# Graph attention layer on one core: TensorE's edge program written out in full, without its loop

**Profile.** The page is one execution under the profiler, slowest core; times in us unless marked ns, Lnnn a source line. Parts: engine busy times, 40 slices in busy tenths (PEclk is TensorE's granted clock), DMA queues, the critical chain, the costliest instruction groups (busy, mean ns, idle before and its releaser), DMA issues. The chain is left out here.

```text
span 2223.7 us, 96880 instructions
## 1 busy us (share of the span) xinstructions
PE 2031.2 (91%) x36512; PEld 1884.5 (85%) x36512; DVE 1439.0 (65%) x4233; ACT 1486.3 (67%) x2383; POOL 1074.0 (48%) x1500
## 2 busy tenths in 40 slices
PE   7999999999999959989989989988989989889995
PEld 7999999999999958878878877877878878778884
DVE  5777777777777746656656555555656656656663
ACT  5888888888888846655555555555555655645663
POOL 2444444444444444645545545545545545545552
PEclk9999999999999979989999999999999999999997
DMA  6999999999999974545555555555655656656641
GB/s 258 390 396 395 392 397 393 393 396 395 393 394 395 393 266 122 157 145 144 163 159 156 173 165 163 175 169 165 180 170 172 183 166 183 181 161 183 183 146 46
DMA packets 138602, 536.60 MB, mean 241 GB/s; under 512 B 23449, under 2 KB 51771, under 8 KB 138290
## 3 DMA queue, kind: packets, MB, share of 16 engines
q1 hardware_dynamic: 90290, 323.01, 40.8%
q0 software_dynamic: 48000, 208.62, 28.2%
HBM read 325.37 MB, written 232.78 MB: 251 GB/s over the span
## 5 line engine op out<-in xcount | busy, mean ns | idle before, releaser
L230 PE MATMUL psum<-w_res,xT 128*128 128x128 f32 x4704 | 590.4, 275 | 2.1 <-DVE res L283 2.0
L230 PEld LDWEIGHTS psum<-w_res,xT 128*128 128x128 f32 x4704 | 557.2, 192 | 2.5 <-issue 2.2
L283 DVE SCALAR_TENSOR_TENSOR res<-psum,xin 128x768 f32<-128x768 f32 x392 | 375.4, 958 | 180.4 <-PE psum L230 180.4
L258 ACT ACTIVATE junk<-res,negmean 128x768 f32<-128x768 f32 x392 | 367.4, 937 | 90.0 <-POOL negmean L341 89.8
L532 POOL DMA_INDIRECT xd<-in_x_dram,idx x201 | 233.0, 1159 | 354.7 <-DVE res L775 313.6
L341 POOL TENSOR_SCALAR negmean<-part 128x1 f32<-128x1 f32 x392 | 184.1, 470 | 411.7 <-DVE res L283 411.7
L714 ACT COPY aggT<-psum 128x768 f32<-128x768 f32 x201 | 160.8, 800 | 314.0 <-PE psum L578 314.0
L578 PE MATMUL psum<-same,y 128*128 128x128 f32 x2412 | 347.7, 299 | 1.6 <-issue 0.6
L241 PE MATMUL psum<-ident,xin 128*128 128x128 f32 x2352 | 322.0, 273 | 8.3 <-DMA xin<-in_x_dram 8.3
L578 PEld LDWEIGHTS psum<-same,y 128*128 128x128 f32 x2412 | 317.0, 209 | 11.6 <-DVE y L799 1.9
L266 ACT COPY xT<-psum 128x768 f32<-128x768 f32 x392 | 311.8, 795 | 9.0 <-PE psum L241 7.9
(11 more groups left out here) (88 smaller groups left out, 2695.7 us busy)
## 6 DMA issues: line engine op xcount, KB each, us to landing
xin<-in_x_dram SPq DMA_DIRECT2D x196, 768.0 KB, 7.3
out_dram<-res SPq DMA_DIRECT2D x195, 768.0 KB, 5.9
dst_row<-in_dst_rows_dram SPq DMA_DIRECT2D x100, 128.0 KB
apart<-apart_rows SPq DMA_DIRECT2D x402, 3.0 KB
xd<-in_x_dram,idx POOLq DMA_INDIRECT x201, 3.9
out_dram<-res,out_idx POOLq DMA_INDIRECT x201, 5.2
passed_terms<-wmd SPq DMA_DIRECT2D x200, 0.2 KB
xs<-in_x_dram,idx POOLq DMA_INDIRECT x196, 4.8
```

What stands on the lines that cost most here:

```text
L230: last = nc.tensor.matmul(ps[:, c * P:(c + 1) * P], xT[:, t % 2, c * P:(c + 1) * P], w_res[:], start=True, stop=True)
L258: nc.scalar.activation(junk[:, j, :], res[:, s, j, :], ACT.Square, bias=negmean[:, s, j, :], accum_out=ssq[:, s, j, :]).then_inc(ssq_ready, 1)
L283: nc.vector.scalar_tensor_tensor(out=res[:, s, j, :], in0=proj_ps(t), scalar=0.0, in1=xin[:, s, j, :], op0=ALU.max, op1=ALU.add, accum_out ...
```

**Timings so far.**

| | before |
|---|---|
| time, median of three runs | 2232.4 us |
| profiled execution's own time | 2225.52 us |
| its span | 2223.7 us |
| PE busy | 2031.2 us (91%) |
| DVE busy | 1439.0 us (65%) |
| ACT busy | 1486.3 us (67%) |
| POOL busy | 1074.0 us (48%) |
| mean granted TensorE clock | 0.959 of full speed |
| PE busy, clock, DMA share, 100 to 800 us | 700.00 of 700 us, 1.00, 1.00 |
| PE busy, clock, DMA share, 960 to 1360 us | 360.21 of 400 us, 0.95, 0.55 |
| PE busy, clock, DMA share, 1360 to 1760 us | 355.50 of 400 us, 0.94, 0.57 |
| PE busy, clock, DMA share, 1760 to 2160 us | 362.38 of 400 us, 0.96, 0.59 |
| instruction queue q8, whole span | 295 packets, 4.83 MB |
| instruction queue q8, from 850 us | 288 packets, 4.72 MB |

**Task.**

```python
x = normal((50000, 768), float32)                 # nodes, H = 12 heads of D = 64
src, dst = int32 (25000,), dst sorted

def gnn(h, W_fc, attn_l, attn_r, W_res, src, dst):
    hh = h.reshape(n, H, D)
    ft = jnp.einsum('nhd,ed->nhe', hh, W_fc)
    a1 = jnp.einsum('nhd,hd->nh', ft, attn_l)
    a2 = jnp.einsum('nhd,hd->nh', ft, attn_r)
    e = jax.nn.leaky_relu(a1[src] + a2[dst], negative_slope=0.2)
    m = jax.ops.segment_max(e, dst, num_segments=n)
    ee = jnp.exp(e - m[dst])
    denom = jax.ops.segment_sum(ee, dst, num_segments=n)
    alpha = ee / denom[dst]
    agg = jax.ops.segment_sum(alpha[:, :, None] * ft[src], dst, num_segments=n)
    res = jnp.einsum('nhd,ed->nhe', hh, W_res)
    return jax.nn.relu((res + agg).reshape(n, H * D))

out = layernorm(x + gnn(x, ...), axis=-1)
```

**Modification.** PE alone no longer goes through `walk`. A new function calls the same `step` for every position from the first to the last, with every pair's number a constant, so that the 29 laps of three positions are 87 steps of straight code. The instructions' order on PE, their shapes and the semaphores they wait for are the same; the other four engines keep their loop.

```diff
@@ -468,6 +468,10 @@
                     start = max(start, at_step[needs(level, last_j) // 2] + 3)
                 at_step[p] = start
             pair_of = {at: p for p, at in at_step.items()}
+
+            def walk_through(step):
+                for pos in range(-AHEAD, max(pair_of) + BEHIND + 1):
+                    step(lambda k=0: Pair(0, pair_of[pos + k]) if pos + k in pair_of else None)
 
             def walk(eng, step):
 
@@ -703,7 +707,7 @@
                             score_dst(later)
                         if lb:
                             turn_src(lb)
-                    walk(pe, step)
+                    walk_through(step)
```

**Forecast.** The prediction took PE to bound the edge stage: 157 us saved by removing its jumps, less 9 us given back, leaves 148 us, so 2232.4 - 148 = 2084 us, with a range of 2068 to 2120 us.

**Outcome.** New time over old: 0.9368, so faster.

The changed kernel takes 2091.51 us (median of four runs, 2086.85 to 2097.16) against 2232.14 us before: 140.6 us less, a ratio of 0.9368 with a 95% interval of 0.9342 to 0.9395.

The account below looks back on a forecast made before the run.

Parts of the forecast that it names:

- The jump makes the instructions come in again: PE's edge loop: the 3.9 us wait opening each lap, 113.6 us in all, is the jump back and refetching of instructions.
- PE comes back slower: Edge stage, after the wait: twelve sums by node take 2.73 us against 1.60, so a jump costs more than 3.77 us idle.
- 5.42 us in each of 29 laps, 157 us: PE's edge loop: a step with a jump lasts 17.23 us, one without 11.81; removing the jumps saves 157 us.
- Some 9 us come back: Edge stage: the vector engine still jumps, so PE waits for its first weighing, some 0.3 us a lap, 9 us in all.
- Straight code arrives as fast: PE's edge stage: laps were fetched anew before too without holding PE up inside, so straight code costs no extra fetch time.
- The strongest way to the slower side: PE's edge stage: fetch falls behind, about 2 us in each of 87 steps, 174 us, giving 2258 us; chance of slower 0.02.

**Why the prediction was right in direction and near in size.**

**The main cause.** PE's jump back to the head of a lap took 5.0 us as the median, 28 times, and writing the program out removes it. With 29 one-lap loops on PE, the branches kept but none taken, the kernel took 2092.41 us, as good as the 2091.51 us of the change. With two laps to a pass, so 15 jumps fewer, it took 74.3 us less, 5.0 us a jump, though 406 of the 522 register instructions of PE's edge stage were still there; the change took 140.6 us less, 5.0 us a jump. These 5.0 us are net of what comes back elsewhere.

**"The jump makes the instructions come in again": held.** Before, the instruction queue brought 9 packets of 16,384 bytes in a lap, after it 7.1 for the same work, so each jump cost about two packets more. Both move while the branch lasts, which ends 1.3 to 2.2 us after the second has landed, at each of the 28 jumps. The prediction took the 4.72 MB of the edge stage as about what all executed instructions need; straight code brought 234 packets, 3.83 MB, and the 54 packets above that come to two a jump. In the first stage, where a lap is 465 records long, a jump took 0.2 us and the queue moved 5 packets in all up to 830 us; with five laps to a pass, 2317 records, it took 6.0 us and the kernel 62.7 us more. The length of the body decides, not the edge stage's work. (The other engines' laps have 56 to 157 records, and their jumps took 0.045 to 0.056 us.) Where between 465 and 1819 records the jump turns dear wasn't tried.

The page "Runtime: NRT & Kernel Launch" of the Trainium skill, section "Instruction fetch mechanics", says that fetching runs ahead in sequence through blocks of 16 KiB, and that a taken branch to a target outside the blocks held waits for a DMA. This case's traces agree: packets of that size, a branch of 0.2 us with the short body, of 5.0 and 6.0 us with the long ones, which ends behind the landing of a packet.

**"PE comes back slower": held.** The prediction took the whole step and not the idle time alone. The granted clock in the loop's stretches was 0.94 to 0.96 before and 1.00 after. In the records each taken jump of the edge loop is followed by 3.4 or 6.8 us at half clock (1.2 in place of 2.4 GHz), after PE stood still for some 4 us. By the profile, PE's busy time falls by 48.4 us for the same 36512 matmuls; idle time alone would have explained 90.2 of the 138.6 us.

**"5.42 us in each of 29 laps, 157 us": mis-sized, too low.** One lap stood for all. Over 84 steps (28 laps) the time between node projections sums to 1163.5 us; at 11.85 us a plain step that is 995.4 us, so the jumps cost 168.1 us, 6.0 us each (single steps with a jump took 16.8 to 19.9 us; the 17.23 us that the prediction took lay below their median of 17.4 us). The steps that hold a jump account for 165.6 of the 168.1 us, at 17.77 us as the mean. And 28 jumps are taken, not 29.

**"Some 9 us come back": mis-sized, and the larger miss.** The wait for the vector engine was as large as predicted, 9.3 us, but more than that wait came back. The same 84 steps take 1023.9 us in the kernel after, 28.5 us above 995.4 us. The vector engine's jump is 12.6 us of them (28 steps of 12.33 in place of 11.88 us); that it is this jump is shown by writing out its program too, which took PE's 9.3 us wait for it off the list. About 2.5 us is a plain step of 11.88 in place of 11.85 us; in nearly every step PE now waits some 0.2 us ahead of the transposes of the source rows, for ScalarE's copy by the trace (11.3 us in 58 waits), and hardly loses by it. 13.4 us remain. Some 6.6 us of them are ten pauses of PE of 0.34 to 1.35 us, spread over the loop, some in the middle of an unbroken run of equal matmuls, where no other engine is waited for. The timeline of the kernel after has one:

```profile
1410.02 0.62 PE L616 MATMUL psum<-w_res,xdT 64*64 64x64 f32 x25
...
1411.08 0.57 PE L616 MATMUL psum<-w_res,xdT 64*64 64x64 f32 x23 [0.45 <-issue]
```

The instruction queue's packets tell what they are: all ten end 1.2 to 1.6 us after a packet has landed, where by chance one in thirteen would. With one-lap loops there are 14 such pauses, 9.6 us, and all 14 end so. So these are instruction blocks that came late to straight code, as far as times alone can show it; no run changed the fetch. The other 6.8 us aren't traced.

So the sum should have been 168 - 28 = 140 us over these laps; it was 157 - 9 = 148 us. Both terms were too small in size, by 11 and by 19 us, and the difference came out 7 us too high. That it came so near is in part luck, as the two misses worked against each other.

**"Straight code arrives as fast": nearly held.** The strongest way to the slower side was a fetch that can't follow in 87 straight steps, about 2 us a step. The lap's inside had already shown it can: steps without a jump ran at 11.85 us before and 11.88 us after. It did come late now and then: the ten pauses are 0.08 us a step, and all of the 13.4 us would be 0.16 us, where the slower side needed 2 us.

**What to carry to other kernels.**

Read the idle time that has "issue" as its releaser by how often it occurs: a count equal to the number of laps names the jump. A loop whose body is long on an engine that sets the pace is then worth writing out, or worth more laps to a pass, since the cost goes by jumps taken (5.0 us each here; with 15 of 28 removed, 74.3 us of the gain came); a short body is better left alone, as five short laps joined into one pass cost 62.7 us here. For the size, compare whole steps with and without the event over many laps, not the idle time of one, and look for the next engine's own jump at the same place.

**What the runs showed that was not expected.**

- The price of a jump isn't the same everywhere. With the DMA share at 1.00 in the first stage, a jump cost 10.4 us: two pauses, 4.14 and 3.63 us at the first, and 10.2 or 6.8 us of half clock. At a share of 0.55 to 0.59 in the edge stage it cost 6.0 us, with one pause of some 3.9 us. The two packets behind a jump start 3.6 to 3.9 and 7.4 to 8.8 us after the branch in the first stage, and both within 2.5 us in the edge stage. That full DMA engines delay them would fit, but it wasn't tested apart.
- The branch took 4.87 us where PE was idle for 3.77 us: what was queued in front of it covers its first microsecond or so.
- The other engines jumped back in 0.045 to 0.056 us as the median, in both stages. The dear jump was PE's alone.
- Written as loops of one lap each, PE's edge program did not keep its register work: a lap of the loop has 18 register instructions besides its branch, a one-lap loop two, and its waits are on constants.
